# A graph attention layer on one core: the numbering of destinations moved behind the node table, the clearing of the sums into the second supertile

## The chip, the cores and the metric

The kernel runs on one core of a Trainium2 chip. The metric is the device time of one execution in microseconds (us), the median of several. Engines are named as the profile names them: PE is TensorE's matmuls and PEld its weight loads, DVE is VectorE, ACT is ScalarE, POOL is GpSimd, SP is the engine that only issues transfers.

## What is computed

One graph layer over 12,500 nodes of 128 features and 400,000 edges of 64 features, sorted by destination. In the reference, cut to what matters (the layer's projection weights are split in a node part and an edge part by the kernel):

```python
h = relu(layernorm(x))
x_proj = concat([h[src], efeats]) @ W_proj.T + b          # 400,000 x 128, 4 heads
e = sum(x_proj * attn_vec, per head)
ex = exp(e - segment_max(e, dst)[dst])
h_neigh = segment_sum(x_proj * ex / segment_sum(ex, dst)[dst], dst)
out = x + layernorm(relu((h_neigh + h) @ W_out.T + b_out)) * gamma + beta
```

## The kernel before

**The head** makes the node table. The nodes are 98 columns of 128 nodes, in 25 groups of four. SP loads `x` into `h` in five pieces (columns 0 to 4, 24, 44, 64 and 98). A group passes the engines over several slots of one loop that is written out on each engine: in slot s DVE takes the moments of group s (L620, L628) and the inverse deviation of group s-1 (L635, L641); ACT takes the square root (L992), normalises in place (L1012) and copies transposed columns (L998); PE transposes (L442) and multiplies with the node weights (L453); DVE adds the bias and puts the rows of group s-4 into `U` (L650). SP writes the rows from `U` to `table_dram` in six pieces (L330), the last of two columns.

**The numbering** gives every edge of a supertile (3,200 edges in a row; there are 125) the running number of its destination among the distinct ones, and to every tile of 128 edges the offset of its block of sums. It runs on 125 partitions, one for each supertile, on rows of 3,200. It was spread over the slots: the destinations `dq` are loaded by SP after the second piece of `x` (L295); in slot 1 DVE compares neighbours (L691), in slot 2 it scans (L695), in slot 5 it makes the offsets (L656 to L671) out of one small PE product (L466); POOL subtracts (L388); from slot 8 on PE transposes 25 blocks in seven rounds (L475), which ACT copies to `ncrel_all` (L1018). The arrays lay in `work`.

**The supertiles.** The rest is a pipeline over 125 supertiles of 25 tiles in nine chunks (`period`). For each tile POOL issues one gather of 128 table rows by source (L403); for each chunk PE multiplies the edge features (L491) and DVE adds the product to the gathered rows (L711). The attention weights of the supertile before are made in steps on PE, DVE and ACT (DVE lines L748 to L817, PE lines L501 to L525). With a lag of six chunks PE forms the sums of a chunk (L539) from selection matrices (ACT L1039, L1045), and DVE adds them into `U` at the blocks' offsets (L861). A gather into a buffer waits until the sums of the supertile two before have read it (L400), so the gathers of supertile 2 wait for the sums of supertile 0.

**Between head and pipeline** DVE waits for all table writes, clears `U` (L700) and `ext` (L701); SP loads metadata, edge features, offsets and segment rows of the first two supertiles (`loads`), and then writes the whole of the cleared `U` over `neigh_dram` (L337), 12,544 rows, for nodes that no edge reaches. At the end the sums are divided and scattered to `neigh_dram` (L420), and a last loop over the 25 groups makes the output.

Of the kernel before, what the change touches and what calls it, by code (L numbers as in the profile page):

```python
# [22 lines left out]
P = 128  # L23
HEADS = 4
D = 128
ED = 64
HD = D // HEADS
TW = D + HEADS
UW = TW + 1
TILES = 25  # L30
# [20 lines left out]
def gnn_layer(nc, x, meta, seg, dq, ef, w_nat, w_t, b_proj, attn, wo_t, b_out, gamma, beta, out):  # L51
# [12 lines left out]
    with ExitStack() as ctx:  # L64
        def sb(name, shape, dt=F32):
            return ctx.enter_context(nc.sbuf_tensor(name, shape, dt))
# [12 lines left out]
        lt_ps, pw_ps, sm_ps = ps[5], ps[6], ps[7]  # L79


        UC = max((BLK + 1) * UW, NC * TW)
        U = sb("U", [P, UC])
        h = sb("h", [P, NC * D])
        WK = max(2 * TILES * UW + 2 * SE, 4 * SE + 1, NC * D)
        work = sb("work", [P, WK])
        G = [work[:, q * TILES * UW:(q + 1) * TILES * UW].rearrange("p (t w) -> p t w", w=UW) for q in range(2)]
        ef_sb = [work[0:ED, 2 * TILES * UW + q * SE:2 * TILES * UW + (q + 1) * SE] for q in range(2)]
# [51 lines left out]
        rstd = sb("rstd", [P, NC])  # L140
        nmr = sb("nmr", [P, NC])
        eps = sb("eps", [P, 1])
        colT = [sb(f"colT{i}", [P, GRP * P]) for i in range(2)]

        act_o = [selmem[:, i * GRP * D:(i + 1) * GRP * D] for i in range(4)]
# [40 lines left out]
        s_boff = sem("s_boff")  # L186
        s_z = sem("s_z")
        s_u0 = sem("s_u0")

        s_meta = [sem(f"s_meta{q}") for q in range(2)]  # L190
        s_seg_in = [sem(f"s_seg_in{q}") for q in range(2)]
# [62 lines left out]
        t_cuts = sorted(set(range(0, NG, 5)) | {NG - 1, NG})  # L254
        WLOADS = 9

        dq_v = work[:, 0:SE + 1].bitcast(I32)
        st_v = work[:, SE + 1:2 * SE + 1]
        c_v = work[:, 2 * SE + 1:3 * SE + 1]
        nc_v = work[:, 3 * SE + 1:4 * SE + 1]  # L260
        BT = min(512 // NS, 4)
        NBT = -(-TILES // BT)

        SCAN_SLOT, BASE_SLOT, IDS_SLOT = 2, 5, 8
        SLOTS = max(NG + 4, IDS_SLOT + NBT + 1)

        def load_nodes(eng, dst, c0, c1, arrived):

# [19 lines left out]
        def _(sp):  # L288
            for i in range(len(x_cuts) - 1):
                if x_cuts[i + 1] == NC:  # L290
                    sp.wait_ge(s_h0, 1)
                load_nodes(sp, h, x_cuts[i], x_cuts[i + 1], s_x[i])
                if i == 1:
                    sp.wait_ge(s_w, 16 * WLOADS)
                    sp.dma_start(dq_v[0:NS, :], dq).then_inc(s_dq, 16)  # L295

            def loads(s, q):

                peel = isinstance(s, int)
                if not peel or s >= 2:  # L300
                    sp.wait_ge(s_add, (s - 1) * CHUNKS)
                    settle(sp)
                    sp.wait_ge(s_id, (s - 1) * 2)
                settle(sp)
                sp.dma_start(meta_sb[q][:], meta[bass.ds(s, 1)].rearrange("o p m -> (o p) m")).then_inc(s_meta[q], 16)
                if not peel or s >= 2:
                    sp.wait_ge(s_e, (s - 1) * CHUNKS)
                settle(sp)
                sp.dma_start(ef_sb[q], ef[bass.ds(s, 1)].rearrange("o d e -> (o d) e")).then_inc(s_ef[q], 16)
                if not peel or s >= 2:  # L310
                    sp.wait_ge(s_acc, (s - 1) * TILES)
                if peel and s == 0:
                    sp.wait_ge(s_boff, 16)
                settle(sp)
                sp.dma_start(boff[q][:], boff_dram[bass.ds(s, 1), :]).then_inc(s_off[q], 16)
                if not peel or s >= 2:
                    sp.wait_ge(s_r, (s - 1) * 5)
                    settle(sp)
                    sp.wait_ge(s_cut, (s - 1) * 4)
                settle(sp)  # L320
                sp.dma_start(seg_sb[q][:], seg[bass.ds(s, 1)].rearrange("o r e -> (o r) e")).then_inc(s_seg_in[q], 16)


            sp.wait_ge(s_seg, 6)
            sp.dma_start(boff_dram, boffs[0:NS, :]).then_inc(s_boff, 16)

            for g0, g1 in zip(t_cuts, t_cuts[1:]):
                sp.wait_ge(s_tab, g1)
                c0, c1 = g0 * GRP, min(g1 * GRP, NC)
                sp.dma_start(cols_of(table, c0, c1), cols_in(U, c0, c1, TW)).then_inc(s_tout, 16)  # L330

            sp.wait_ge(s_segt, 1 + NBT)
            loads(0, 0)
            loads(1, 1)

            sp.wait_ge(s_u0, 1)
            sp.dma_start(cols_of(neigh, 0, NC), cols_in(U, 0, NC)).then_inc(s_z, 16)  # L337
            with nc.Fori(0, TURNS, engines=(sp.engine,), hint_back_edge=True) as k:
                for j in range(UNROLL):
                    loads(k * UNROLL + 2 + j, j % 2)  # L340
# [35 lines left out]
        def _(pool):  # L376
# [7 lines left out]
            pool.iota(iota[:], pattern=[[1, 2 * P]], base=0, channel_multiplier=0,  # L384
                      allow_small_or_imprecise_dtypes=True).then_inc(s_const, 1)

            pool.wait_ge(s_seg, 7)
            pool.tensor_tensor(nc_v[0:NS, :].rearrange("p (t e) -> p t e", e=P),  # L388
                               base[0:NS, :].unsqueeze(2).to_broadcast([NS, TILES, P]),
                               c_v[0:NS, :].rearrange("p (t e) -> p t e", e=P), ALU.subtract).then_inc(s_rel, 1)  # L390
            pool.wait_ge(s_segt, 1 + NBT)
            pool.wait_ge(s_tout, 16 * (len(t_cuts) - 1))

            def gathers(s, q, turn):
# [31 lines left out]
        def _(pe):  # L426
# [29 lines left out]

            for sl in range(SLOTS):
                if 3 <= sl < NG + 3:
                    table_rows(sl - 3)
                if 1 <= sl <= NG:  # L460
                    transposes(sl - 1)

                if sl == SCAN_SLOT + 1:
                    pe.wait_ge(s_seg, 1)
                    pe.wait_ge(s_wc, 5)
                    pe.matmul(ps[6][0:NS, 0:1], tri[0:NS, 0:NS], c_v[0:NS, SE - 1:SE], start=True,  # L466
                              stop=True).then_inc(s_segt, 1)
                b = sl - IDS_SLOT
                if 0 <= b < NBT:
                    if b == 0:  # L470
                        pe.wait_ge(s_rel, 1)
                    if b >= 2:
                        pe.wait_ge(s_segc, b - 1)
                    for i, t in enumerate(range(b * BT, min(b * BT + BT, TILES))):
                        mm = pe.transpose(ps[6 + b % 2][:, i * NS:(i + 1) * NS], nc_v[0:NS, t * P:(t + 1) * P],  # L475
                                          ident[0:NS, 0:NS])
                    mm.then_inc(s_segt, 1)

            pe.wait_ge(s_segc, NBT)
            pe.wait_ge(s_tab, NG)  # L480

            def edge_part(s, q, turn, c):

# [114 lines left out]
        def _(dve):  # L598
            dve.memset(ablk[:], 0.0).then_inc(s_blk, 1)
            dve.memset(eps[:], EPS)  # L600
            dve.memset(h[:, (NC - 1) * D:NC * D], 0.0).then_inc(s_h0, 1)

            def weight_columns(step):
# [68 lines left out]

            for sl in range(SLOTS):
                if sl < NG:
                    c0, k = group(sl)
                    i = x_piece[sl]
                    dve.wait_ge(s_x[i], 16 * count_nodes(x_cuts[i], x_cuts[i + 1]))
                    bn_stats(sl, h[:, c0 * D:(c0 + k) * D], s_st)
                if 1 <= sl <= NG:
                    inverse(sl - 1, s_sq, s_nm)  # L680
                if sl < NG:
                    bn_aggr(sl, s_st)
                if 1 <= sl <= NG:
                    minus_mean(sl - 1, s_nm)
                if sl in (0, 1):
                    weight_columns(sl)
                if 4 <= sl < NG + 4:
                    store_rows(sl - 4)
                if sl == SCAN_SLOT - 1:
                    dve.wait_ge(s_dq, 16)  # L690
                    dve.tensor_tensor(st_v[0:NS, :], dq_v[0:NS, 1:SE + 1], dq_v[0:NS, 0:SE],  # L691
                                      ALU.not_equal).then_inc(s_first, 1)
                if sl == SCAN_SLOT:
                    dve.wait_ge(s_first, 1)
                    dve.tensor_tensor_scan(c_v[0:NS, :], st_v[0:NS, :], st_v[0:NS, :], 0.0, ALU.add, ALU.max).then_inc(s_seg, 1)  # L695
                if sl == BASE_SLOT:
                    block_offsets()

            dve.wait_ge(s_tout, 16 * (len(t_cuts) - 1))
            dve.memset(U[:], 0.0).then_inc(s_u0, 1)  # L700
            dve.memset(ext[:], -BIG).then_inc(s_u0, 1)  # L701
            dve.wait_ge(s_segt, 1 + NBT)
            dve.wait_ge(s_u0, 2)

            def add_chunk(s, q, turn, c):

# [156 lines left out]
            def period(s, q, turn, offs, new=True, att=True, old=True, cur=True):  # L863
# [5 lines left out]
                for c in range(CHUNKS):  # L869
# [1 line left out]
                    if c < LAG and old:  # L871
                        v, tiles = s - 2, chunk_tiles(c + CHUNKS - LAG)
                    if c == LAG and cur:
                        if isinstance(s, int) and s == 1:
                            dve.wait_ge(s_z, 16)
                        offs = offsets(1 - q, turn - 1 + q)
                        rescale(s - 1, offs[0])
                    if c >= LAG and cur:
# [28 lines left out]
                return offs  # L907

            period(0, 0, 0, None, att=False, old=False, cur=False)
            period(1, 1, 0, None, old=False)  # L910
            with nc.Fori(0, TURNS, engines=(dve.engine,), hint_back_edge=True) as k:
                for j in range(UNROLL):
# [58 lines left out]
        def _(act):  # L971
# [28 lines left out]
            for sl in range(SLOTS):  # L1000
# [6 lines left out]
                if 1 <= sl <= NG:  # L1007
# [3 lines left out]
                        col = h[:, i * D:(i + 1) * D]  # L1011
                        ins = act.activation(col, col, ACT.Relu, bias=nmr[:, i:i + 1], scale=rstd[:, i:i + 1])  # L1012
                    ins.then_inc(s_ac, 1)
                b = sl - IDS_SLOT - 1
                if 0 <= b < NBT:
                    act.wait_ge(s_segt, b + 2)
                    t0, t1 = b * BT, min(b * BT + BT, TILES)
                    act.copy(ncrel_all[:, t0:t1, :],  # L1018
                             ps[6 + b % 2][:, 0:(t1 - t0) * NS].rearrange("p (t s) -> p t s", s=NS)).then_inc(s_segc, 1)
            act.wait_ge(s_segc, NBT)  # L1020

            def ids_of(s, q):
# [120 lines left out]
```

## Time and profile before

| | |
|---|---|
| time, median of 3 runs | 4312.49 us (4312.2 to 4326.35) |
| span of the profiled execution | 4329.8 us |
| busy share of PE, PEld, DVE, ACT, POOL | 84%, 73%, 72%, 55%, 71% |
| mean granted TensorE clock | 0.814 |
| gathers | 3,125, from 113.6 us to 4100 us |

The span is what the profiler saw from the first to the last instruction of one execution; of that execution no other time is listed, and its span alone is 17.3 us over the median of the timed runs. All positions below are us from that span's start. A busy share is a mean over stages with different limits.

### The profile page before, as it was taken

What the parts mean: (1) busy time and instruction counts of PE and PEld (TensorE: products, weight loads), DVE (VectorE), ACT (ScalarE), POOL (GpSimd) and SP (SyncE); (2) the same over time, 40 slices, a digit from 0 to 9 for tenths busy, and PEclk for the clock granted to TensorE, in tenths of its full rate; (3) what the DMA queues carried; (4) which work ended last, traced back from release to release, by engine and by line L of the source; (5) the groups of instructions that cost most, each with busy time, mean ns of one, the idle gap of its engine ahead of it and who ended that gap; (6) DMA issues with size and microseconds to landing.
All of it is one profiled execution on the core that took longest, in us unless ns stands there. A gap on an engine that the chain in (4) does not pass through costs nothing.

```text
span 4329.8 us, 90216 instructions
## 1 busy us (share of the span) xinstructions
PE 3628.9 (84%) x21236; PEld 3160.5 (73%) x21236; DVE 3110.1 (72%) x9489; ACT 2395.0 (55%) x5081; POOL 3084.7 (71%) x3232
## 2 busy tenths in 40 slices
PE   4688888888888888888888888888888888888868
PEld 3577777777777777777777777777777777777757
DVE  6577777777777777777777777777777777777755
ACT  5355555555555555555555556555555555555534
POOL 0777777777777777777777777777777777777655
PEclk9678878877888888878887888888878788788878
DMA  5533333333333333333333333333333333333244
GB/s 134 150 80 88 77 78 86 78 78 86 77 80 85 79 87 81 83 83 78 88 79 80 87 79 87 79 88 79 82 84 79 85 79 78 87 79 85 68 117 122
DMA packets 204876, 374.56 MB, mean 87 GB/s; under 512 B 74705, under 2 KB 138850, under 8 KB 196495
## 3 DMA queue, kind: packets, MB, share of 16 engines
q0 software_dynamic: 103136, 217.81, 20.9%
q1 hardware_dynamic: 100202, 154.02, 14.9%
q14 instruction: 235, 1.93, 0.2%
q10 hardware_dynamic: 1282, 0.46, 0.1%
q8 instruction: 21, 0.34, 0.0%
HBM read 346.20 MB, written 25.88 MB: 86 GB/s over the span
## 4 chain that ended last, share of the span: by engine, by line
PE 46%; issue 15%; DVE 13%; DMA 10%; POOL 10%; DVEq 3%; ACT 1%; POOLq 0%; SPq 0%; ACTq 0%
PE ps L539 29%; PE ps L491 12%; POOL work L403 9%; DMA work<-table_dram,meta 9%; DVE U L861 5%; DVE ext L764 1%; DVE work L841 1%; DVEq L848 1%; DVE work L711 1%; DVEq L861 1%; DVE suf L750 1%; DVE ccomp L777 1%; DVE carry L773 1%; PE ps L525 1%; POOL neigh_dram L420 1%
## 5 line engine op out<-in xcount | busy, mean ns | idle before, releaser
L403 POOL DMA_INDIRECT work<-table_dram,meta x3125 | 2955.9, 946 | 1088.5 <-issue 917.9
L539 PE MATMUL ps<-work,selmem 128*128 128x133 f32 x12500 | 2188.3, 334 | 197.9 <-DVE U L861 98.4
L539 PEld LDWEIGHTS ps<-work,selmem 128*128 128x128 f32 x12500 | 1930.2, 233 | 337.9 <-DVE U L861 252.6
L861 DVE TENSOR_TENSOR U<-U,ps 128x266 f32 x3125 | 1327.4, 425 | 628.2 <-PE ps L539 536.5
L1045 ACT ACTIVATE selmem<-selmem 128x768 f32<-128x768 f32 x1125 | 895.3, 796 | 1302.0 <-PE ps L539 1275.8
L1039 ACT ACTIVATE selmem<-iota,ncrel 128x256 f32<-128x256 f32 x3125 | 1354.6, 493 | 1.3 <-issue 1.3
L491 PE MATMUL ps<-we,work 64*128 64x132 f32 x6250 | 1197.3, 332 | 38.0 <-DVE work L711 26.5
L491 PEld LDWEIGHTS ps<-we,work 64*128 64x128 f32 x6250 | 952.3, 222 | 224.6 <-issue 103.7
L711 DVE TENSOR_TENSOR work<-work,ps 128x396 f32<-128x396 f32 x1125 | 590.3, 525 | 190.4 <-DMA work<-table_dram,meta 186.1
L841 DVE TENSOR_TENSOR work<-work,ps 128x384 f32<-128x384 f32 x1125 | 576.3, 512 | 0.0
L525 PE MATMUL ps<-r,hot 1*128 1x4 f32 x250 | 60.9, 312 | 165.9 <-DVE r L817 163.1
L525 PEld LDWEIGHTS ps<-r,hot 1*128 1x128 f32 x250 | 50.0, 247 | 192.6 <-DVE r L817 189.1
L512 PE MATMUL ps<-ident,ccomp 1*100 1x1 f32 x250 | 28.6, 181 | 192.2 <-DVE ccomp L777 192.2
L827 DVE TENSOR_SCALAR fac<-ps 128x4 f32<-128x4 f32 x125 | 20.3, 162 | 226.7 <-issue 226.7
L512 PEld LDWEIGHTS ps<-ident,ccomp 1*100 1x100 f32 x250 | 21.6, 125 | 213.1 <-issue 213.1
L420 POOL DMA_INDIRECT neigh_dram<-U,rowi x98 | 122.0, 1245 | 75.4 <-DVE U L937 46.1
L1062 ACT ACTIVATE rr<-dr 1x4 f32<-1x4 f32 x125 | 25.5, 204 | 243.9 <-DVE dr L812 188.4
L1059 ACT ACTIVATE pt<-dd 100x128 f32<-100x128 f32 x125 | 38.7, 310 | 172.5 <-DVE dd L794 172.5
L620 DVE BATCH_NORM_STATS2 stats<-selmem 128x6 f32<-128x128 f32 x98 | 21.4, 281 | 84.0 <-ACT selmem L1096 84.0
L582 PE MATMUL ps<-ident,h 128*128 128x128 f32 x196 | 45.4, 320 | 35.0 <-DMA U<-neigh_dram 35.0
L1053 ACT COPY lc<-work 128x100 f32<-128x100 f32 x125 | 45.8, 366 | 47.6 <-DVE work L711 46.4
L764 DVE COPY ext<-ps 1x400 f32<-1x400 f32 x125 | 69.3, 554 | 0.0
(110 smaller groups left out, 1945.6 us busy)
## 6 DMA issues: line engine op xcount, KB each, us to landing
work<-in_ef SPq DMA_DIRECT2D x125, 800.0 KB
work<-table_dram,meta POOLq DMA_INDIRECT x3125
seg<-in_seg SPq DMA_DIRECT2D x125, 50.8 KB
neigh_dram<-U SPq DMA_DIRECT2D x1, 6272.0 KB, 25.4
U<-neigh_dram SPq DMA_DIRECT2D x24, 256.0 KB, 2.9
out_h<-selmem SPq DMA_DIRECT2D x24, 256.0 KB, 2.3
table_dram<-U SPq DMA_DIRECT2D x4, 1320.0 KB, 6.7
meta<-in_meta SPq DMA_DIRECT2D x125, 37.5 KB
```

The lines of the kernel that those rows point to most:

```text
L403: pool.indirect_dma_start(G[q][:, t, 0:TW], None, table, bass.IndirectOffsetOnAxis(ap=meta_sb[q][:, t:t + 1], axis=0)).then_inc(s_gat[q][c ...
L420: pool.indirect_dma_start(neigh, bass.IndirectOffsetOnAxis(ap=rowi[:, b:b + 1], axis=0), U[:, b * UW:b * UW + D], None, bounds_check=N - 1 ...
L491: mm = pe.matmul(bank[:, i * TW:(i + 1) * TW], ef_sb[q][:, t * P:(t + 1) * P], we[:], start=True, stop=True)
L512: mm = pe.transpose(sm_ps[0:GH, 400 + i:401 + i], ccomp[0:1, i * GH:(i + 1) * GH], ident[0:1, 0:1])
L525: pe.matmul(sm_ps[:, 404:404 + HEADS], hot[0:1, :], r1[0:1, :], start=True, stop=True).then_inc(s_rf, 1)
L539: mm = pe.matmul(agg_ps[t % 3][:, b * UW:(b + 1) * UW], sel[cc % 3][:, t - cc * CT, b * P:(b + 1) * P], G[pe_slot[0]][:, t, :], start=True ...
L711: dve.tensor_tensor(rows, rows, e_ps[(q * CHUNKS + c) % 2][:, 0:len(ts) * TW].rearrange("p (t w) -> p t w", w=TW), ALU.add).then_inc(s_add, 1)
L764: dve.tensor_copy(ext[0:1, :, :, 1:TILES + 1], sm_ps[0:1, 0:4 * GH].rearrange("o (k h t) -> o k h t", k=4, h=HEADS)).then_inc(s_car, 1)
L841: dve.tensor_tensor(rows, rows, w.unsqueeze(3).to_broadcast([P, len(ts), HEADS, HD]), ALU.mult).then_inc(s_f, 1)
L861: dve.tensor_tensor(two, two, agg_ps[t % 3][:, 0:2 * UW], ALU.add).then_inc(s_acc, 1)
L1039: act.activation(dist[par][:, i, :], iota[:], ACT.Abs, bias=ncrel[q][:, t:t + 1]).then_inc(s_dist, 1)
L1045: act.activation(sel[cc % 3][:, 0:len(ts), :], dist[par][:, 0:len(ts), :], ACT.Relu, bias=1.0, scale=-1.0).then_inc(s_sel, 1)
```

## The change

- The numbering leaves the slots. DVE does it in one piece after its last table row and after all table writes have landed; POOL's subtraction goes to DVE; PE's product and transposes and ACT's copies follow their slot loops, ahead of the first edge products.
- Its arrays lie in `U` (three rows of 3,200) and `selmem` instead of `work`, which the first supertiles' rows and edge features use.
- `U` is cleared between the first and the second supertile of DVE's program (`clear_sums`). The rows of `neigh_dram` are written from a new block `zeros` of 128 columns, read 98 times.
- SP: `dq` is loaded behind all of `x` and waits for no weights. Supertile 0's loads are issued ahead of the table writes, supertile 1's behind them, the offsets' loads after the offsets' own write, and the rows of zeros after that.
- POOL no longer waits for the numbering before its first gather.

```diff
@@ SP
-                if i == 1:
-                    sp.wait_ge(s_w, 16 * WLOADS)
-                    sp.dma_start(dq_v[0:NS, :], dq).then_inc(s_dq, 16)
+            sp.dma_start(dq_v[0:NS, :], dq).then_inc(s_dq, 16)
...
-            sp.wait_ge(s_seg, 6)
-            sp.dma_start(boff_dram, boffs[0:NS, :]).then_inc(s_boff, 16)
-
+            loads(0, 0)
             for g0, g1 in zip(t_cuts, t_cuts[1:]):
                 sp.wait_ge(s_tab, g1)
...
-            sp.wait_ge(s_segt, 1 + NBT)
-            loads(0, 0)
             loads(1, 1)
 
-            sp.wait_ge(s_u0, 1)
-            sp.dma_start(cols_of(neigh, 0, NC), cols_in(U, 0, NC)).then_inc(s_z, 16)
+            sp.wait_ge(s_seg, 6)
+            sp.dma_start(boff_dram, boffs[0:NS, :]).then_inc(s_boff, 16)
+            sp.wait_ge(s_boff, 16)
+            load_offsets(0, 0)
+            load_offsets(1, 1)
+
+            sp.wait_ge(s_zero, 1)
+            sp.dma_start(cols_of(neigh, 0, NC), zeros[:].unsqueeze(1).to_broadcast([P, NC, D])).then_inc(s_z, 16)
@@ POOL
-            pool.wait_ge(s_seg, 7)
-            pool.tensor_tensor(nc_v[0:NS, :].rearrange("p (t e) -> p t e", e=P),
-                               base[0:NS, :].unsqueeze(2).to_broadcast([NS, TILES, P]),
-                               c_v[0:NS, :].rearrange("p (t e) -> p t e", e=P), ALU.subtract).then_inc(s_rel, 1)
-            pool.wait_ge(s_segt, 1 + NBT)
             pool.wait_ge(s_tout, 16 * (len(t_cuts) - 1))
@@ PE, behind the slots
+            pe.wait_ge(s_tab, NG)
+            pe.wait_ge(s_seg, 1)
+            pe.matmul(ps[6][0:NS, 0:1], tri[0:NS, 0:NS], c_v[0:NS, SE - 1:SE], start=True, stop=True).then_inc(s_segt, 1)
+            for b in range(NBT):
+                if b == 0:
+                    pe.wait_ge(s_rel, 1)
+                if b >= 2:
+                    pe.wait_ge(s_segc, b - 1)
+                for i, t in enumerate(range(b * BT, min(b * BT + BT, TILES))):
+                    mm = pe.transpose(ps[6 + b % 2][:, i * NS:(i + 1) * NS], nc_v[0:NS, t * P:(t + 1) * P],
+                                      ident[0:NS, 0:NS])
+                mm.then_inc(s_segt, 1)
             pe.wait_ge(s_segc, NBT)
@@ DVE
             dve.wait_ge(s_tout, 16 * (len(t_cuts) - 1))
-            dve.memset(U[:], 0.0).then_inc(s_u0, 1)
+            dve.tensor_tensor(st_v[0:NS, :], dq_v[0:NS, 1:SE + 1], dq_v[0:NS, 0:SE], ALU.not_equal).then_inc(s_first, 1)
             dve.memset(ext[:], -BIG).then_inc(s_u0, 1)
-            dve.wait_ge(s_segt, 1 + NBT)
-            dve.wait_ge(s_u0, 2)
+            dve.wait_ge(s_first, 1)
+            dve.tensor_tensor_scan(c_v[0:NS, :], st_v[0:NS, :], st_v[0:NS, :], 0.0, ALU.add, ALU.max).then_inc(s_seg, 1)
+            block_offsets()
+            dve.wait_ge(s_seg, 7)
+            dve.tensor_tensor(nc_v[0:NS, :].rearrange("p (t e) -> p t e", e=P),
+                              base[0:NS, :].unsqueeze(2).to_broadcast([NS, TILES, P]),
+                              c_v[0:NS, :].rearrange("p (t e) -> p t e", e=P), ALU.subtract).then_inc(s_rel, 1)
+
+            def clear_sums():
+
+                dve.wait_ge(s_segt, 1 + NBT)
+                dve.memset(U[:], 0.0).then_inc(s_u0, 1)
+                dve.wait_ge(s_u0, 2)
...
-                        if isinstance(s, int) and s == 1:
-                            dve.wait_ge(s_z, 16)
...
             period(0, 0, 0, None, att=False, old=False, cur=False)
+            clear_sums()
             period(1, 1, 0, None, old=False)
```

## Rows read from the trace of the kernel before

**Rows 1.** The table gathers over the whole span, and what ended POOL's idle time.
```profile
L403 POOL DMA_INDIRECT work<-table_dram,meta x3125: 938/944/1161, 113.6 to 4099.6; - x196
...
  issue: 917.9, 2786
  PE ps L539: 165.4, 322
```

**Rows 2.** Timeline of ScalarE: start, duration, instruction; one square root per slot.
```profile
12.19 0.30 ACT L992 ACTIVATE sd<-mv,eps 128x4 f32<-128x4 f32 x1 [2.54 <-DVE mv L628]
...
34.55 0.30 ACT L992 ACTIVATE sd<-mv,eps 128x4 f32<-128x4 f32 x1 [20.52 <-DVE mv L628]
...
58.18 0.30 ACT L992 ACTIVATE sd<-mv,eps 128x4 f32<-128x4 f32 x1 [0.23 <-DVE mv L628]
...
81.54 0.34 ACT L992 ACTIVATE sd<-mv,eps 128x4 f32<-128x4 f32 x1
...
99.17 0.35 ACT L992 ACTIVATE sd<-mv,eps 128x2 f32<-128x2 f32 x1
```

**Rows 3.** Timeline of the numbering in its old slots, all engines.
```profile
29.83 3.50 DVE L691 TENSOR_TENSOR work<-work 125x3200 f32<-125x3200 int32 x1 [17.32 <-DMA work<-in_dq]
...
34.48 6.82 DVE L695 TENSOR_TENSOR_SCAN work<-work 125x3200 f32<-125x3200 f32 x1
...
49.21 0.15 DVE L659 COPY off<-ps 125x1 f32<-125x1 f32 x1
...
50.72 5.53 POOL L388 TENSOR_TENSOR work<-base,work 125x3200 f32<-125x3200 f32 x1 [48.79 <-DVE base L671]
...
51.75 4.52 DVE L641 SCALAR_TENSOR_TENSOR nmr<-mv,rstd 128x4 f32<-128x4 f32 x1
```

**Rows 4.** Windows of 5 us, all engines; last: clock, DMA share, GB/s.
```profile
20.00:25.00 5.00, 0.00 (x0) 0.00 (x0) 0.00 (x0) 0.00 (x0) 0.00 (x0) 1.00 0.49 147
...
35.00:40.00 5.00, 1.11 (x4) 0.71 (x4) 5.00 (x1) 1.39 (x4) 0.00 (x0) 1.00 1.06 291
```

**Rows 5.** Timeline from the last table row to the end of the clearing.
```profile
104.52 1.11 DVE L650 TENSOR_TENSOR U<-ps,bias 128x264 f32<-128x264 f32 x3 [0.48 <-PE ps L453]
...
113.59 1.16 POOL L403 DMA_INDIRECT work<-table_dram,meta  x1 [57.34 <-issue]
115.04 11.03 DVE L700 MEMSET U<- 128x13167 f32 x1 [9.40 <-issue]
...
126.09 0.42 DVE L701 MEMSET ext<- 1x432 f32 x1
```

**Rows 6.** The DMA view, first 220 us: size and time from issue to landing.
```profile
neigh_dram<-U SPq DMA_DIRECT2D x1, 6272.0 KB, 25.4
...
table_dram<-U SPq DMA_DIRECT2D x1, 132.0 KB, 6.5
```

**Rows 7.** Timeline of DVE through the first and second supertile.
```profile
150.14 0.29 DVE L711 TENSOR_TENSOR work<-work,ps 128x132 f32<-128x132 f32 x1 [1.14 <-DMA work<-table_dram,meta]
...
152.59 0.42 DVE L748 TENSOR_TENSOR_SCAN pre<-cut,ps 100x128 f32<-100x128 f32 x1
...
158.47 0.55 DVE L764 COPY ext<-ps 1x400 f32<-1x400 f32 x1
...
168.73 0.57 DVE L711 TENSOR_TENSOR work<-work,ps 128x396 f32<-128x396 f32 x1 [2.23 <-DMA work<-table_dram,meta]
```

**Rows 8.** Timeline of TensorE from the first attention step to the first sums.
```profile
154.60 0.37 PE L506 MATMUL ps<-ident,cutmin 100*1 100x100 f32 x1
...
164.11 0.37 PE L522 MATMUL ps<-ident,pt 100*128 100x100 f32 x1
165.59 1.68 PE L491 MATMUL ps<-we,work 64*128 64x132 f32 x6 [1.11 <-DVE work L711]
...
169.93 3.03 PE L539 MATMUL ps<-work,selmem 128*128 128x133 f32 x12
...
174.51 3.03 PE L539 MATMUL ps<-work,selmem 128*128 128x133 f32 x12
```

More of the change, by code:

```diff
@@ L79, in gnn_layer @@
         lt_ps, pw_ps, sm_ps = ps[5], ps[6], ps[7]
-        UC = max((BLK + 1) * UW, NC * TW)
+        UC = max((BLK + 1) * UW, NC * TW, 3 * SE)
         U = sb("U", [P, UC])
         h = sb("h", [P, NC * D])
-        WK = max(2 * TILES * UW + 2 * SE, 4 * SE + 1, NC * D)
+        WK = max(2 * TILES * UW + 2 * SE, NC * D)
         work = sb("work", [P, WK])
@@ L142, in gnn_layer @@
         eps = sb("eps", [P, 1])
+        zeros = sb("zeros", [P, D])
         colT = [sb(f"colT{i}", [P, GRP * P]) for i in range(2)]
@@ L188, in gnn_layer @@
         s_u0 = sem("s_u0")
+        s_zero = sem("s_zero")
         s_meta = [sem(f"s_meta{q}") for q in range(2)]
@@ L255, in gnn_layer @@
         WLOADS = 9
[L257 to L260, printed above, removed]
+        dq_v = selmem[:, 0:SE + 1].bitcast(I32)
+        st_v, c_v, nc_v = (U[:, i * SE:(i + 1) * SE] for i in range(3))
         BT = min(512 // NS, 4)
         NBT = -(-TILES // BT)
-        SCAN_SLOT, BASE_SLOT, IDS_SLOT = 2, 5, 8
-        SLOTS = max(NG + 4, IDS_SLOT + NBT + 1)
+        SLOTS = NG + 4
         def load_nodes(eng, dst, c0, c1, arrived):
@@ L292, in _, with load_offsets @@
                 load_nodes(sp, h, x_cuts[i], x_cuts[i + 1], s_x[i])
-                if i == 1:
-                    sp.wait_ge(s_w, 16 * WLOADS)
-                    sp.dma_start(dq_v[0:NS, :], dq).then_inc(s_dq, 16)
+            sp.dma_start(dq_v[0:NS, :], dq).then_inc(s_dq, 16)
+            def load_offsets(s, q):
+                settle(sp)
+                sp.dma_start(boff[q][:], boff_dram[bass.ds(s, 1), :]).then_inc(s_off[q], 16)
             def loads(s, q):
@@ L311, in loads @@
                     sp.wait_ge(s_acc, (s - 1) * TILES)
[L312 to L315, printed above, removed]
+                    load_offsets(s, q)
                 if not peel or s >= 2:
@@ L461, in _ @@
                     transposes(sl - 1)
[L463 to L477, printed above, removed]
+            pe.wait_ge(s_tab, NG)
[10 more added lines that the diff above has]
+                mm.then_inc(s_segt, 1)
             pe.wait_ge(s_segc, NBT)
-            pe.wait_ge(s_tab, NG)
             def edge_part(s, q, turn, c):
@@ L600, in _ @@
             dve.memset(eps[:], EPS)
+            dve.memset(zeros[:], 0.0).then_inc(s_zero, 1)
             dve.memset(h[:, (NC - 1) * D:NC * D], 0.0).then_inc(s_h0, 1)
@@ L688, in _ @@
                     store_rows(sl - 4)
[L689 to L697, printed above, removed]
+            dve.wait_ge(s_dq, 16)
             dve.wait_ge(s_tout, 16 * (len(t_cuts) - 1))
-            dve.memset(U[:], 0.0).then_inc(s_u0, 1)
+            dve.tensor_tensor(st_v[0:NS, :], dq_v[0:NS, 1:SE + 1], dq_v[0:NS, 0:SE], ALU.not_equal).then_inc(s_first, 1)
             dve.memset(ext[:], -BIG).then_inc(s_u0, 1)
-            dve.wait_ge(s_segt, 1 + NBT)
-            dve.wait_ge(s_u0, 2)
+            dve.wait_ge(s_first, 1)
[9 more added lines that the diff above has]
+                dve.wait_ge(s_u0, 2)
             def add_chunk(s, q, turn, c):
@@ L1013, in _ @@
                     ins.then_inc(s_ac, 1)
[L1014 to L1019, printed above, removed]
+            for b in range(NBT):
+                act.wait_ge(s_segt, b + 2)
+                t0, t1 = b * BT, min(b * BT + BT, TILES)
+                act.copy(ncrel_all[:, t0:t1, :],
+                         ps[6 + b % 2][:, 0:(t1 - t0) * NS].rearrange("p (t s) -> p t s", s=NS)).then_inc(s_segc, 1)
             act.wait_ge(s_segc, NBT)
```

## The prediction

> **What bounds the kernel now.** I read the page's busy shares first, and they mislead: PE shows 84% and POOL 71%, but POOL's row leaves out the time between two gathers. The row of the gathers tells more: 3,125 of them at a median of 0.944 us, with idle time put down to "issue" of 917.9 us, 57.3 of which lie before the first one; (917.9 - 57.3) / 2785 is 0.31 us for each. A gather that nothing holds thus follows the last after 1.25 us, and 3,124 of them make 3,905 us of the 3,986 us between the first and the last. Idle time put down to PE's sums is 165.4 us in 322 places, of which 322 x 0.31 = 100 is that same gap, so some 65 us are real waits [rows 1]. The middle of the kernel runs at POOL's pace, with PE close behind it. What the change can move is when the gathers begin, and how often they are held at the start.
>
> Then the timeline of the head. The first gather starts at 113.59 [rows 5]. Before it ACT's square roots show one slot each: eight slots from 81.54 to 99.17 take 17.63 us, 2.20 us a slot, where nothing but the table is made. The slots ahead of them are longer [rows 2], and what lengthens them is the numbering [rows 3].
>
> **What leaves the slots.** From the roots' starts [rows 2], against 2.20 us a slot:
> - 12.19 to 34.55, one slot, 22.36 us: DVE waits 17.32 us for the destinations and compares for 3.50 [rows 3]. Saved: 20.2.
> - 34.55 to 58.18, five slots, 23.63 us against 11.0: the scan of 6.82, the offsets, and DVE's 4.52 us in an instruction of 128 x 4 beside POOL's subtraction of 5.53 [rows 3]. Saved: 12.6.
> - 58.18 to 81.54, nine slots, 23.36 us against 19.8: the seven copies and the transposes. Saved: 3.5.
>
> Together 36.3 us: 23 slots from 12.19 end at 62.9 instead of 99.17. Two things can take from it. The first: `x` must arrive in time. Slot 6 needs the third piece at 23, slot 11 the fourth at 34, slot 16 the last at 45. While the destinations load, the 16 DMA engines are half idle (share 0.49, 147 GB/s); later `x` flows at 291 GB/s [rows 4], at which its 6.4 MB are 22 us of work. Without the destinations in front it should be there in time; had the third piece landed only at 30, as the destinations did [rows 3], slot 6 would wait 6.6 us. The second: PE comes out of idle time, so its first slots may be longer, and the weights' landing is shared with more of `x`. I take 1.8 us for both, an estimate, between nothing and 6.6 + 1.8. **The table ends 34.5 us earlier** (28 to 36).
>
> **From the table to the gathers.** The last row ends at 105.63, the first gather starts 8.0 us later [rows 5]. The last write lands 6.5 us after its issue [rows 6], so the wait is for that write; the metadata that was loaded behind it is there early now. SP has the longer queue in front of the table writes (destinations, supertile 0's 0.9 MB): DVE waited 17.3 us for the destinations [rows 3]; behind 22 us of `x`, and even at twice that wait, they land by 60, ahead of the last write at 71. Cost nothing; if that cover were gone, the gathers would begin as much later. I keep 8.0 us. Write e for the end of the last table row: e was 105.63 and becomes 71.1, the gathers begin at e + 8.0.
>
> **What comes behind the table on DVE.** DVE wakes at the landing, e + 6.7. Then compare 3.50, scan 6.82, PE's product and hops about 1.1, the offsets 1.5 (49.21 to 50.72) [rows 3]. The subtraction on DVE is not in the trace: between the compare's 3.50 for the same shape and POOL's 5.53; the first is the same engine, so 3.5. That is e + 23.3. PE's 25 transposes: at 0.25 us each, as the sums of this stretch show (12 in 3.03 [rows 8]), 6.3 us, with hops and the last copy 7.5: e + 31. Meanwhile POOL gathers, and the transfer of the chunks goes on; behind PE's wait are queued its edge products, behind them DVE's additions. From e + 31 they catch up at one chunk in 1.68 us, PE's edge product here [rows 8]: nine chunks and the first hop end near e + 46. Data would allow e + 44.8, where the last addition ended before (150.43 - 105.63 [rows 7]). So the numbering itself costs only about 1 us: the 31 us of gathers for supertile 0 cover it.
>
> The clearing has no cover. Before, it lay beside the first gathers. Its row shows 11.03 us from 115.04. But the last write was issued at the last row's end and landed 6.5 us later [rows 6], at 112.1; DVE had nothing else to wait for, and the next instruction starts at 126.09 [rows 5]: it is between 11.0 and 14.0. I take 13.7, for the idle time ahead of the row has no other owner. This sum ends the clearing at e + 59.7 (56 to 60).
>
> The Trainium skill (VectorE: DVE Perf Modes, Zero memsets can be issued as uint32) has a memset at one cycle per element, for 13,167 elements at DVE's 0.96 GHz 13.7 us, an estimate from that page; the row alone says 11.03, and by it all that follows would be 2.7 us earlier.
>
> Behind it DVE runs the second supertile's steps, for which data already lie there: the addition 0.57, the scans and PE's small transposes from 152.59 to 154.97, from 158.47 to 164.48 the carries up to PE's last transpose, then a copy, a weighting and the sixth addition [rows 7, 8]: 0.6 + 2.4 + 6.0 + 0.9 = 9.9. The sixth addition starts at e + 69.6; before it started at 168.73, e + 63.1. I take a lag of 5.5 us, since part of the hops overlaps (2 to 8).
>
> **What the lag costs POOL.** PE's first sums began at 169.93 and the second chunk's ended at 177.54 [rows 8], e + 71.9. POOL has issued 50 gathers at e + 8 + 62.5 = e + 70.5 and 53 at e + 74.3, and its gathers of the second chunk of supertile 2 wait for those sums. At a lag of 5.5 they end at e + 77.4: POOL loses 3.1 us, hops 0.3: **3.5 us** (nothing at a lag of 2, 6 at a lag of 8). The rest of the lag is data waiting for DVE where DVE waited for data, and is worth nothing.
>
> **Sum.** 34.5 - 3.5 = 31.0 us. The profiled execution's span would go from 4329.8 to 4298.8; the same 31 taken from the median of the runs gives **4281.5 us**. That the span lies 17 us over the median says how much one execution can differ, not what the head costs: nothing in the head depends on the middle's clock.
>
> The rest costs nothing by the rows: the writing of zeros moves the same 12,544 rows (25.4 us [rows 6]) and begins some 10 us later after the gathers' start; clearing 128 more columns is under 0.2 us.
>
> **Rivals.**
> 1. *The gathers are held by DVE.* The long instructions of the numbering now lie beside gathers, which no row of before shows; in the head DVE and POOL did hold each other, 4.52 us in an instruction of 128 x 4 [rows 3]. If POOL stood still for compare, scan and subtraction, 13.8 us, the gathers would end 13.8 later and DVE's lag of 5.5 would vanish in it: 34.5 - 13.8 = 20.7, 4291.8 us. Against it: the steady pace of 1.25 us a gather holds over 4,000 us in which DVE is busy 72% of the time. The Trainium skill (SBUF, Who interferes with whom) says that a VectorE instruction with two SBUF inputs contends with a GpSimd instruction that reads SBUF, and not with one that only writes; by that rule the trace agrees for the subtraction (4.52 us); no row shows it for gathers.
> 2. *The start is gained and lost again in the middle.* If the 65 us of POOL's waits for PE are set by when TensorE's clock falls rather than by where the work stands, an earlier start may meet more of them. The runs of before themselves differ by 14 us. Worth 15 to 31 us less: 4297 to 4312.
> 3. *Slower: the writing of zeros.* Its source is now one block of 128 columns read 98 times. It begins near e + 22, and supertile 2's metadata queue behind it; POOL wants them at e + 70.5. At 25.4 us it ends at e + 48. Every us beyond 48 us of duration delays the gathers one for one; the gain is gone at 48 + 31 = 79 us, and past 101 us, four times the row, the kernel is slower by over 0.5%: 4334.
> 4. *`x` or the queue in front paces the head* (a wait of 6.6 us in slot 6): 4288. It stays on the forecast's side.
>
> **Chances.** Half a per cent, 21.6 us, is about what a measurement of this kernel tells from no change, so faster begins below 4291. Forecast with rival 4 as its edge 0.73; rival 1 0.08; rival 2 0.12; rival 3 0.03; something not named 0.04, half of it no change. Faster 0.73, within 0.22, slower 0.05. Range: the best case is 36.3 with no wait of POOL, 4276; a longer one from chance in the middle 4274. Upward it takes in rival 1 and the near end of rival 2, 4297.
>
> **What would show it.** Square roots 2.2 us apart from the second on, the last near 64; no wait of DVE for `x` above 1 us; first gather near 79; compare, scan and subtraction directly behind the last landing, at 3.5, 6.8 and 3.5; gathers still 1.25 apart beside them; the clearing from near 117 to 131 with only supertile 1's additions behind it; first sums near 141 and about 3 us of waits of POOL there; from then on the same pace as before. It would be wrong if the slots stay above 2.5 us, if gathers stop beside the numbering, if the row of zeros takes over 48 us, or if the waits of POOL in the middle grow by ten us or more.

## The result

| | before | changed |
|---|---|---|
| median, us | 4315.71 (11 runs) | 4298.04 (11 runs) |
| range, us | 4302.4 to 4328.8 | 4278.4 to 4303.9 |
| span of the profiled execution | 4329.8 | 4283.7 |

The ratio, the median over all pairs of one run of each kernel, is 0.9946, with an interval from 0.9927 to 0.9964: 0.36 to 0.73% faster, 16 to 32 us of 4316. The forecast of 31 us lies just inside that interval; 0.9946 itself is 23 us, where the two medians in the table are 17.7 us apart. The two profiled spans differ by 46 us, and most of what that has over 23 arises behind the 401st gather, as the last part of the experiments shows.

### The profile page after: what moved, and what is told of

Read it like the earlier page. It is cut to its first block, busy times and chain, and to the rows that moved or that the text cites. A ratio compares the mean times of both kernels' runs of the same rounds, so it can differ in the third digit from the quotient of the medians.

```text
span 4283.7 us, 90216 instructions
## 1 busy us (share of the span) xinstructions
PE 3591.4 (84%) x21236; PEld 3123.9 (73%) x21236; DVE 3104.6 (72%) x9491; ACT 2396.8 (56%) x5081; POOL 3086.5 (72%) x3231
## 3 DMA queue, kind: packets, MB, share of 16 engines
q1 hardware_dynamic: 100202, 154.02, 15.4%
## 4 chain that ended last, share of the span: by engine, by line
PE 48%; DVE 15%; issue 14%; DMA 12%; POOL 7%; DVEq 3%; ACT 1%; POOLq 0%; ACTq 0%; SPq 0%
PE ps L530 30%; PE ps L482 12%; DMA work<-table_dram,meta 11%; POOL work L398 7%; DVE U L856 5%; DVE ext L759 1%; DVE work L836 1%; DVEq L843 1%; DVE suf L745 1%; DVE work L706 1%; DVEq L856 1%; PE ps L583 1%; PE ps L584 1%; DVE ccomp L772 1%; DVE carry L766 1%
## 5 line engine op out<-in xcount | busy, mean ns | idle before, releaser
L482 PE MATMUL ps<-we,work 64*128 64x132 f32 x6250 | 1176.3, 327 | 23.6 <-DVE work L706 23.0
L482 PEld LDWEIGHTS ps<-we,work 64*128 64x128 f32 x6250 | 933.4, 218 | 207.1 <-issue 84.6
L573 PEld LDWEIGHTS ps<-ident,h 128*128 128x128 f32 x196 | 36.6, 233 | 33.2 <-issue 31.4
## 6 DMA issues: line engine op xcount, KB each, us to landing
neigh_dram<-zeros SPq DMA_DIRECT2D x1, 6272.0 KB, 25.7
```

Source lines behind the costliest of these rows:

```text
L482: mm = pe.matmul(bank[:, i * TW:(i + 1) * TW], ef_sb[q][:, t * P:(t + 1) * P], we[:], start=True, stop=True)
L573: pe.matmul(yT, h[:, cols], ident[:], start=True, stop=False)
```

## The profile after

First the head. ACT's timeline of the changed kernel (start, duration), the square root again standing for a slot, to be laid beside [rows 2]:

```profile
14.17 0.30 ACT L986 ACTIVATE sd<-mv,eps 128x4 f32<-128x4 f32 x1 [3.23 <-DVE mv L620]
15.91 0.28 ACT L986 ACTIVATE sd<-mv,eps 128x4 f32<-128x4 f32 x1
17.64 0.28 ACT L986 ACTIVATE sd<-mv,eps 128x4 f32<-128x4 f32 x1
...
62.69 0.35 ACT L986 ACTIVATE sd<-mv,eps 128x4 f32<-128x4 f32 x1
64.89 0.35 ACT L986 ACTIVATE sd<-mv,eps 128x2 f32<-128x2 f32 x1
```

From 14.17 to 64.89 are 23 slots of 2.21 us on average, and the last root comes 34.3 us earlier than at 99.17. The start at 14.17 instead of 12.19 is the later landing of the weights, for which DVE waits 7.53 us where it waited 5.80 before:

```profile
12.71 0.14 DVE L600 MEMSET rowi<- 128x98 int32 x1 [7.53 <-DMA bias<-in_b_proj]
```

DVE's row in the kernel before:

```profile
10.72 0.14 DVE L608 MEMSET rowi<- 128x98 int32 x1 [5.80 <-DMA bias<-in_b_proj]
```

Behind that DVE never waits for `x`.

Then the place where table, numbering and gathers meet, in DVE's and POOL's timelines of the changed kernel:

```profile
70.24 1.11 DVE L642 TENSOR_TENSOR U<-ps,bias 128x264 f32<-128x264 f32 x3 [0.48 <-PE ps L448]
78.26 3.49 DVE L684 TENSOR_TENSOR U<-selmem 125x3200 f32<-125x3200 int32 x1 [6.91 <-DMA table_dram<-U]
...
82.13 6.75 DVE L687 TENSOR_TENSOR_SCAN U<-U 125x3200 f32<-125x3200 f32 x1
...
91.22 3.50 DVE L690 TENSOR_TENSOR U<-base,U 125x3200 f32<-125x3200 f32 x1
```

```profile
79.12 3.66 POOL L398 DMA_INDIRECT work<-table_dram,meta  x1 [77.19 <-DMA table_dram<-U]
83.09 6.55 POOL L398 DMA_INDIRECT work<-table_dram,meta  x1 [0.30 <-issue]
89.95 0.94 POOL L398 DMA_INDIRECT work<-table_dram,meta  x1 [0.30 <-issue]
91.20 0.94 POOL L398 DMA_INDIRECT work<-table_dram,meta  x1 [0.30 <-issue]
92.45 3.09 POOL L398 DMA_INDIRECT work<-table_dram,meta  x1 [0.30 <-issue]
95.85 0.94 POOL L398 DMA_INDIRECT work<-table_dram,meta  x1 [0.30 <-issue]
```

The first gather starts at 79.12, 34.5 us before its place in [rows 5]. But three of the first five gathers are not 0.94 long: 3.66, 6.55 and 3.09. The comparison ends at 81.75, the scan at 88.88, the subtraction at 94.72; each time the gather that runs beside it ends 0.8 to 1.0 us later, as if it did its own work only then. Against the starts before (113.59, 115.06, then 1.25 apart) POOL loses 2.5, 5.6 and 2.15 us, 10.3 together. The clearing, which is longer than any of the three and reads nothing, holds no gather: those beside it last 0.94 and 0.95 us. From the sixth gather to the fiftieth the lead over the kernel before is 24.21 us, unchanged, and at the 401st it is 24.6 (622.20 against 597.62).

The clearing and the first sums, from DVE's and PE's timelines of the changed kernel:

```profile
122.19 0.29 DVE L706 TENSOR_TENSOR work<-work,ps 128x132 f32<-128x132 f32 x1 [0.62 <-DMA work<-table_dram,meta]
125.17 11.03 DVE L697 MEMSET U<- 128x13167 f32 x1 [2.69 <-PE ps L482]
136.24 0.57 DVE L706 TENSOR_TENSOR work<-work,ps 128x396 f32<-128x396 f32 x1
```

```profile
147.50 3.03 PE L530 MATMUL ps<-work,selmem 128*128 128x133 f32 x12
152.08 3.03 PE L530 MATMUL ps<-work,selmem 128*128 128x133 f32 x12
```

The row of the clearing again shows 11.03 us, and again idle time without an owner stands ahead of it: from the end of the last addition, 122.48, to the next instruction are 13.76 us. The first sums come 22.4 us earlier than in [rows 8], 1.8 less than the gathers' lead.

Over the whole span, the gathers' line (durations in ns, least, median, greatest; then idle us and times by cause), against [rows 1], and the row of zeros, against [rows 6]:

```profile
L398 POOL DMA_INDIRECT work<-table_dram,meta x3125: 938/944/6555, 79.1 to 4057.0; - x196
...
  issue: 866.4, 2779
  PE ps L530: 140.2, 322
```

```profile
neigh_dram<-zeros SPq DMA_DIRECT2D x1, 6272.0 KB, 25.7
```

The greatest duration alone gives the hold away: 6.6 us where it was 1.2.

## The experiments

Starts of gathers in every profiled execution, in us, from POOL's timelines. The first gather of the kernels with an equal head starts between 78.0 and 80.5 us, but from there to the eleventh gather the changed kernel and its repetition e5 take 22.97 and 22.96 us, where the end time of a run varies by 25 us. So most of what follows is judged by the distance from the first gather. In the expectations "the 60th" and "the 80th" gather count from nought; they are the 61st and the 81st here.

| kernel | 1st | 11th | 61st | 401st | last | first sums |
|---|---|---|---|---|---|---|
| before | 113.59 | 126.30 | 188.71 | 622.2 | 4099.6 | 169.93 |
| changed | 79.12 | 102.09 | 164.65 | 597.6 | 4057.0 | 147.50 |
| e1, operands in PSUM | 78.47 | 93.68 | 159.03 | 590.1 | 4066.3 | 142.63 |
| e2, scan twice | 78.03 | 107.70 | 170.20 | 603.3 | 4052.8 | 153.06 |
| e3, numbering earlier | 79.43 | 97.39 | 159.90 | 593.6 | 4060.1 | 142.68 |
| e4, second half alone | 114.10 | 126.81 | 189.31 | 619.2 | 4075.4 | 172.18 |
| e5, changed again | 80.50 | 103.46 | 165.98 | 598.4 | 4050.3 | 148.84 |
| e6, no hold | 79.28 | 91.98 | 155.28 | 590.7 | 4060.9 | 138.14 |
| e7, and clearing spread | 80.33 | 93.04 | 156.03 | 589.9 | 4040.5 | 137.56 |
| e8, only clearing spread | 78.22 | 101.19 | 164.40 | 591.8 | 4033.5 | 145.92 |

**e1: two operands from PSUM.**

```diff
-            dve.tensor_tensor_scan(c_v[0:NS, :], st_v[0:NS, :], st_v[0:NS, :], 0.0, ALU.add, ALU.max).then_inc(s_seg, 1)
+            dve.memset(ps[7][0:NS, 504:505], 0.0).then_inc(s_first, 1)
+            dve.tensor_tensor_scan(c_v[0:NS, :], st_v[0:NS, :], ps[7][0:NS, 504:505].to_broadcast([NS, SE]), 0.0,
+                                   ALU.add, ALU.max).then_inc(s_seg, 1)
...
-                              base[0:NS, :].unsqueeze(2).to_broadcast([NS, TILES, P]),
+                              ps[7][0:NS, 0:TILES].unsqueeze(2).to_broadcast([NS, TILES, P]),
```

> The changed kernel, with the scan's second operand and the subtraction's offset read from PSUM, so that each has one SBUF input; the comparison keeps two. Theory (a long DVE instruction with two SBUF inputs holds one gather until it ends): the first gather stays held by the comparison (3.7 us long instead of 0.95), the gathers beside the scan and the subtraction are 0.95 us like all others, and the eleventh gather starts near 94.4 us instead of 102.1. Rival (any long DVE instruction holds a gather): the eleventh at 102.1. Rival (the gathers are late because the last table writes and their queue are): also 102.1.

DVE's and POOL's timelines of this kernel, in order of time:

```profile
77.61 3.49 DVE L684 TENSOR_TENSOR U<-selmem 125x3200 f32<-125x3200 int32 x1 [6.96 <-DMA table_dram<-U]
...
78.47 3.66 POOL L398 DMA_INDIRECT work<-table_dram,meta  x1 [76.54 <-DMA table_dram<-U]
...
81.58 6.75 DVE L688 TENSOR_TENSOR_SCAN U<-U,ps 125x3200 f32<-125x3200 f32 x1
...
82.44 0.95 POOL L398 DMA_INDIRECT work<-table_dram,meta  x1 [0.31 <-issue]
...
90.67 3.49 DVE L692 TENSOR_TENSOR U<-ps,U 125x3200 f32<-125x3200 f32 x1
91.18 0.94 POOL L398 DMA_INDIRECT work<-table_dram,meta  x1 [0.31 <-issue]
```

The scan and the subtraction last as long as before and hold no gather; the comparison, whose two inputs lie in SBUF, holds the first for the same 3.66 us. The eleventh gather starts at 93.68 (94.4 expected). So neither the length of a DVE instruction nor the late table write is the cause, but its second input from SBUF. Behind that gain a wait appears that the changed kernel does not have: between the fiftieth and the 51st gather 4.06 us instead of 1.25, POOL waiting for the first sums.

```profile
142.38 0.95 POOL L398 DMA_INDIRECT work<-table_dram,meta  x1 [0.30 <-issue]
146.44 0.94 POOL L398 DMA_INDIRECT work<-table_dram,meta  x1 [3.12 <-PE ps L530]
```

Of the 7.8 us won at the eleventh gather 5.0 are left at the 61st, both counted from the first. That wait of 2.8 us over the usual 0.3 is what the prediction had forecast, and the last part comes back to it.

**e2: the scan twice**, the first time into the row that the subtraction overwrites.

```diff
+            dve.tensor_tensor_scan(nc_v[0:NS, :], st_v[0:NS, :], st_v[0:NS, :], 0.0, ALU.add, ALU.max)
             dve.tensor_tensor_scan(c_v[0:NS, :], st_v[0:NS, :], st_v[0:NS, :], 0.0, ALU.add, ALU.max).then_inc(s_seg, 1)
```

> The changed kernel with the scan of 6.8 us done twice, first into the row that the subtraction overwrites. Theory (DVE holds POOL): one more gather is held, and the eleventh gather starts 5 to 7 us later, at 107 to 109. Rival (what POOL loses comes from PE's and DVE's lag only, as the prediction had it): the first 50 gathers do not move, the eleventh starts at 102.1.

DVE's two scans, then POOL's timeline:

```profile
81.03 6.75 DVE L687 TENSOR_TENSOR_SCAN U<-U 125x3200 f32<-125x3200 f32 x1
87.71 6.79 DVE L688 TENSOR_TENSOR_SCAN U<-U 125x3200 f32<-125x3200 f32 x1
```

```profile
78.03 3.66 POOL L398 DMA_INDIRECT work<-table_dram,meta  x1 [76.10 <-DMA table_dram<-U]
81.99 13.27 POOL L398 DMA_INDIRECT work<-table_dram,meta  x1 [0.30 <-issue]
95.57 0.94 POOL L398 DMA_INDIRECT work<-table_dram,meta  x1 [0.30 <-issue]
```

One gather is held through both scans, 13.27 us; it does not get in between them. From the first gather to the eleventh are 29.67 us instead of 22.97: 6.7 us more for 6.8 us of scan. What is added to a hold that has begun counts in full.

**e3: the numbering from the fourth table write on.** Its rows of `U` are free when the first four writes have landed; they get a semaphore of their own. POOL still waits for all six, and the clearing of `U` for the last two.

```diff
-                sp.dma_start(cols_of(table, c0, c1), cols_in(U, c0, c1, TW)).then_inc(s_tout, 16)
+                sp.dma_start(cols_of(table, c0, c1), cols_in(U, c0, c1, TW)).then_inc(s_tfirst if c0 < 80 else s_tout, 16)
...
-            dve.wait_ge(s_tout, 16 * (len(t_cuts) - 1))
+            dve.wait_ge(s_tfirst, 16 * 4)
```

> The changed kernel, where DVE starts the numbering when the first four of the six table writes have landed (the rows of U that it overwrites), while the last two are in flight. Theory: the comparison starts right behind the last table row, at 71.4 instead of 78.3, and ends before the first gather; the first gather is held by the scan's rest (about 3 us instead of 2.7 + 5.6 for two gathers), one by the subtraction (2 to 3); the eleventh starts at 96 to 97.5. Rival (the hold is a fixed start-up cost of the first gathers): the eleventh at 102.1.

Mostly as expected: the comparison starts at 71.15 and holds nothing, the scan's rest makes the first gather 3.30 us long, and the eleventh starts at 97.39. The subtraction holds the third gather, which lasts 4.04 us: a loss of 3.1, just over the 2 to 3 expected.

**e4: the second half of the change alone**, on the kernel before: `clear_sums` between the first two supertiles and zeros from the block, with the numbering in its slots.

```diff
-            dve.memset(U[:], 0.0).then_inc(s_u0, 1)
             dve.memset(ext[:], -BIG).then_inc(s_u0, 1)
...
             period(0, 0, 0, None, att=False, old=False, cur=False)
+            clear_sums()
             period(1, 1, 0, None, old=False)
```

> The kernel before, with only the second part of the change: U cleared between the first and the second supertile, zeros from the small block; the numbering stays in its slots. Prediction's step: first gather at 113.6 as before; the clearing without cover makes the first sums 4 to 6 us later than 169.9, and POOL waits about 3 us for them between the 50th and the 60th gather. Rival (the clearing costs nothing on POOL's path): the 80th gather starts at 213.7 as before. Rival (the writing of zeros from a small block is slow): its landing takes far over the 25.4 us of before.

The first gather is at 114.10, the 61st 75.2 us behind it as in the kernel before (75.1): the clearing costs POOL 0.1 us. The first sums come 1.7 us later relative to the first gather (58.1 against 56.3), not 4 to 6. The zeros take 30.3 us, but they no longer wait for the clearing: they are issued at 112.48 instead of 126.09 and have landed at 142.81 instead of 151.48. So up to the 61st gather all that the change brings comes from its first half, and the price expected for the second was too high.

**e5 to e7: the changed kernel again, the hold removed, and the clearing spread as well**, all timed beside the same runs of the kernel before. e6 joins the edits of e1 and e3, so that the comparison is over before the first gather. e7 adds:

```diff
-                dve.memset(U[:], 0.0).then_inc(s_u0, 1)
...
+                dve.memset(U[:, c * UC // CHUNKS:(c + 1) * UC // CHUNKS], 0.0).then_inc(s_u0, 1)
...
                     if new:
                         add_chunk(s, q, turn, c)
+                    if isinstance(s, int) and s == 0:
+                        clear_part(c)
```

> The changed kernel once more, as the yardstick on this chip. All theories: first gather near 79, the 60th near 164.7, the time 0.5% under the kernel before, within the interval of before (0.9927 to 0.9964).

> The changed kernel with both edits: numbering from the fourth table write on, scan and subtraction with one SBUF input. Theory: the comparison is over before the first gather and nothing holds POOL; the eleventh gather starts 12.5 us behind the first, near 91.5 (102.1 in the changed kernel). Now the lag of PE and DVE from the clearing shows, as the prediction had it: sums near 140, a wait of POOL of 2 to 4 us at the 50th to the 53rd gather, the 60th near 157 instead of 164.7. Time 7 to 8 us under the changed kernel, if the middle is alike; rival (the gain is lost again in the middle): none.

> As e6, and U is cleared in nine parts, one behind each addition of the first supertile, where DVE waits for gathers. Theory: the second supertile's steps wait for data only, first sums near 135 to 137, POOL waits for nothing, the 60th gather 75 us behind the first, near 154. Time 10 us under the changed kernel. Rival (POOL's wait at the 50th gather comes from elsewhere than the clearing): the 60th gather as in e6.

| kernel | median of 6, us | range | ratio to before (4318.19, 11 runs) |
|---|---|---|---|
| e5 | 4288.13 | 4266.5 to 4302.0 | 0.9933 (0.9907 to 0.9959) |
| e6 | 4287.33 | 4275.1 to 4299.5 | 0.9922 (0.9903 to 0.9942) |
| e7 | 4272.70 | 4268.4 to 4284.7 | 0.9903 (0.9884 to 0.9921) |

e5 starts its first gather 1.5 us later than expected and is otherwise as expected. In e6 no gather is held beside the numbering:

```profile
79.28 1.16 POOL L400 DMA_INDIRECT work<-table_dram,meta  x1 [77.34 <-DMA table_dram<-U]
...
84.07 3.49 DVE L694 TENSOR_TENSOR U<-ps,U 125x3200 f32<-125x3200 f32 x1
84.49 0.94 POOL L400 DMA_INDIRECT work<-table_dram,meta  x1 [0.30 <-issue]
...
146.54 0.94 POOL L400 DMA_INDIRECT work<-table_dram,meta  x1 [1.11 <-PE ps L532]
```

The wait for the sums that the prediction spoke of is now there, 0.8 us at 146.54, where 2 to 4 were expected. The 61st gather is 9.5 us nearer to the first than in e5 (76.0 against 85.5), and yet the medians differ by 0.8 us. In the two profiled executions e6's middle is 18 us longer than e5's, so the lead may well be lost in what the middle varies by; the other runs were not traced, and that is not shown for them. e7's median is 15.4 us under e5's, more than its 9.8 at the 61st gather; the intervals against the kernel before overlap, so the time alone does not separate them. e7 has the lowest median of the kernels timed more than once. By the gathers it is hardly faster than e6 (75.7 against 76.0 us to the 61st): the wait of 0.8 us at the 54th is gone, which shows that it came from the clearing, but one gather beside the spread clearing took 1.54 us instead of 0.94. Its lead in the median over e6 is not explained by these.

**e8: the clearing spread, in the changed kernel**, by the edit of e7 alone.

> The changed kernel with only the clearing spread over the first supertile; the numbering holds POOL as in the changed kernel. Theory (the lag was hidden behind the 10 us that POOL had lost): the first sums come some 8 to 11 us earlier than 147.5, and not one gather moves: the 60th near 164.7. Rival (the lag costs POOL 3.5 us, the prediction's step): the 60th near 161.

Half a miss. No gather moves forward: the 61st is 86.2 us behind the first, against 85.5. But the first sums are 67.7 us behind the first gather, against 68.4: 0.7 us earlier and not 8 to 11. With POOL's 10 us lost, the gathered rows and not DVE set when the second supertile can go on: before the addition that leads to the first sums, at 144.54, DVE waits 2.27 us for them. Neither the lag nor the clearing costs the changed kernel more than 0.15 us. One gather beside the spread clearing took 1.75 us, as one in e7 did 1.54; why is open.

**The middle.** From the 401st to the last gather all ten executions do the same work. The table has its length, what of it POOL was idle beyond the usual 0.31 us before a gather (a sum over the trace), and the mean granted TensorE clock of the whole execution:

| | before | e1 | e6 | e3 | changed | e4 | e5 | e7 | e2 | e8 |
|---|---|---|---|---|---|---|---|---|---|---|
| us | 3477 | 3476 | 3470 | 3467 | 3459 | 3456 | 3452 | 3451 | 3450 | 3442 |
| idle beyond 0.31 | 70 | 69 | 64 | 59 | 53 | 51 | 45 | 44 | 42 | 35 |
| clock | 0.814 | 0.813 | 0.822 | 0.818 | 0.823 | 0.823 | 0.821 | 0.826 | 0.821 | 0.826 |

The profiled execution of the kernel before was the slowest of them. Of the 46.1 us between the spans, 24.6 had been won at the 401st gather, 18.0 came from the middle and 3.5 from the end. Kernels that differ in the head only (e1 and e8 are both the changed kernel there but for a few us) lie 35 us apart in the middle. Between the shortest and the longest middle are 36 us, and POOL's idle time differs by 35: the gathers themselves take 2,575 to 2,577 us in all ten. So what varies is how long POOL waits, and most of that is waiting for PE's sums: 61 of the 70 us in the kernel before, 24 of the 35 in e8; the rest has no owner in the trace. The two longest middles go with the lowest clock, but e6 with 0.822 has the third longest, so the clock does not explain all of it. Why the clock differs from run to run was not tried.

## Why the prediction came out high

The direction and the place of the gain held; the size of 31 us stands against 24 by the gathers and 23 by the time. What happened is in essence rival 1, to which the prediction gave 8 in 100, and one of its own signs of being wrong, gathers that stop beside the numbering, was seen. The range was from 4274 to 4297 beside a median of 4312.5, a gain of 15.5 to 38.5 us; the measured gain lies in it, though the median of 4298.0, beside a kernel before that now measured 4315.7, is itself 1 us above. That the gain lies in the range does not speak for the mechanism, since the range had been drawn wide enough to hold rival 1. And two errors of opposite sign met: a loss of 10.3 us that was put at nothing, and one of 3.5 us that was 0.15. By luck the second took back part of the first: without it the forecast would have been off by 10 us and not by 7.

- **The table ends 34.5 us earlier**: right. The last table row ends at 71.35 (71.1 forecast), the roots are 2.21 apart on average, and the first gather is 34.5 us earlier. The slots' sum of 36.3 less 1.8 is what is there. The weights land 2.0 us later; PE does make DVE wait in two early slots, 2.26 and 0.52 us, but the first two slots take only 1.7, and the sum of the slots is as forecast.
- **"I keep 8.0 us" to the first gather, the queue in front costs nothing**: right, 7.8.
- **The numbering costs only about 1 us, "the 31 us of gathers for supertile 0 cover it"**: this is the step that failed. It took the gathers as running beside the numbering untouched. POOL lost 10.3 us there. The argument set against rival 1, that the steady pace holds while DVE is busy 72% of the time, proved nothing: the long instructions of the numbering have no like in the middle, where DVE's longest takes 0.57 us, and a busy share does not tell how many inputs an instruction has in SBUF. The row that bore on it was DVE's 4.52 us beside POOL's subtraction [rows 3]: it ends at 56.27, the subtraction at 56.25. That this is the same hold seen from the other side is likely, not tested. That e1 frees POOL by moving one operand shows the cause; e2 shows that it scales.
- **Rival 1's price**, 13.8 us and a gain of 20.7: too high, since POOL loses only what lies behind the start of the gather that is held. The three instructions start 0.9, 1.0 and 1.2 us before that, and the gather at 91.20, begun just before the subtraction, is not held. Measured: 10.3 and 24.2. By the rule that the prediction cites from the Trainium skill (SBUF — State Buffer, Who interferes with whom), a VectorE instruction with two SBUF inputs contends with a GpSimd instruction that reads SBUF. The trace now agrees with it for gathers too, whose indices lie in SBUF. The same section has a `tensor_tensor` not stalling a DMA that GpSimd issues; here two of them, the comparison and the subtraction, held gathers for 3.66 and 3.09 us, and the measurement decides. That it is the reading of the indices that is held was not tested.
- **The clearing, 13.7 us**: right. In the changed kernel the next instruction comes 13.8 us after the last one's end, and in e1 to e6 likewise, while its row shows 11.03. The Trainium skill's cycle for each element (VectorE: DVE Perf Modes, Zero memsets can be issued as uint32) and the trace agree once the idle time ahead of the row is counted in.
- **What the lag costs POOL, 3.5 us**: wrong in size for the changed kernel, where it is 0.15 us. The lag of the first sums, counted from the first gather and without what the holds took, is 1.8 us there and not 5.5. It is 1.7 in e4, with a cost of 0.1, and 2.5 in e6, with a cost of 0.9. In e1 it is 5.3, and POOL waits 2.8. So the step from lag to cost was about right (nothing at 2, 3.5 at 5.5), and the lag was mis-sized. It had the first supertile end at e + 44.8, from a trace in which the zeros were being written right then. In the two kernels with that write still in flight, before and e1, the last addition of the first supertile starts 5.4 and 5.1 us behind the end of its 25th gather; where the write has landed by then (changed, e2, e3, e4) it is 1.6 to 1.7 us. For e1 the landing is an estimate: issued at 92.93 and as long as the 25.7 us of the changed kernel, the write ends near 118.6, behind the last addition at 117.17. So the late additions go with the writing of the zeros in six traces; no run moved that write alone. In the changed kernel the hold delays the gathers, so that the zeros land (119.11) before the 25th gather ends (120.50); with the scan and the subtraction freed in e1, they do not, and the lag is back.
- **Rival 2** (the gain is lost in the middle): did not happen: POOL's idle time in the middle is less than before, 53 against 70 us. But its ground was real. The middle varies by 36 us, nearly all of it POOL's idle time, and no order by where the head ends is seen in ten traces.
- **Rival 3** (the writing of zeros is slow): no, 25.7 us in the changed kernel. **Rival 4**: no wait for `x`.

## What to carry to other kernels

Work moved beside another engine's stream is only free if the two do not hold each other: count how many inputs of each long VectorE instruction lie in SBUF before laying it over gathers issued by GpSimd, and put the small one in PSUM, which here gave back 7.8 of 10.3 us. Judge a change of some 10 us by a mark in the trace behind the changed part (here the start of the 61st gather), not by the end time of a kernel whose middle varies by 36 us. A wait that a change might create costs only what it has over the slack: a lag of 1.8 us cost 0.15 here, one of 5.3 cost 2.8. And a bottleneck that is removed can bring such a wait back, as e1 showed.

## What the runs showed of the hardware

- A gather issued by POOL beside a VectorE instruction with two SBUF inputs of 3,200 elements ends 0.8 to 1.0 us after that instruction: 3.66, 6.55, 3.09 us long instead of 0.94, and 13.27 beside two scans in a row. With one of the inputs in PSUM, the same scan (6.75 us) and subtraction (3.49 us) held nothing. A gather begun before such an instruction (91.20, the subtraction at 91.22) was not held.
- The subtraction of 125 x 3200 took 3.50 us on DVE, 5.53 on POOL.
- The row of DVE's long memset shows 11.03 us, while it occupies the engine for 13.7; the rest, 2.69 us, stands as idle time ahead of the row, put down to whatever was last waited for. For a ninth of it, 1,463 elements, the row shows 1.28 us with 0.25 ahead of it.
- Ten executions did equal work between the 401st and the last gather in 3,442 to 3,477 us, and POOL's waits made the difference (35 to 70 us).
